# Gated graph network on eight cores: layers 0 to 3 on pairs of graphs, the last layer by graph

### What does this kernel compute?

```python
h = relu(layernorm(x))
A = (adj != 0)
for l in range(5):
    m = h @ weight[l]
    agg = einsum('bij,bid->bjd', A, m)
    gi, gh = agg @ w_ih.T + b_ih, h @ w_hh.T + b_hh
    i_r, i_z, i_n = split(gi, 3); h_r, h_z, h_n = split(gh, 3)
    r, z = sigmoid(i_r + h_r), sigmoid(i_z + h_z)
    n = tanh(i_n + r * h_n)
    h = (1 - z) * n + z * h
x = x + h * mask
h = relu(layernorm(x))
d = (adj.sum(-1) + 1e-5) ** -0.5
x = x + (d[:, None] * adj * d[None, :]) @ (h @ w) + bias
```

### Which lines change?

A unit is one layer of a pair of graphs (0, 1) or (2, 3) in layers 0 to 3, and one layer of one graph in the last: 8 wide units and 4 narrow ones. The two graphs lie side by side in tiles and PSUM banks of 512 columns; gate matmuls, gate functions, the sums of the GRU cell, `z * h` and the split of h work on a whole unit, while transposes, aggregation and their splits stay by graph. The banks of hn and in are single now, those of transposes and aggregation double; the candidate goes to an SBUF tile instead of back into PSUM. The weights are loaded on ScalarE's queue and x ahead of all adjacencies on SyncE's. The rest of u is taken from PSUM by VectorE, and ScalarE's copy of u falls away with GpSimd's rounding of it. The first normalization is all on VectorE. At the end graphs 0 and 1 have their rest of h2 and their result on GpSimd (before: 0 alone), the warm-up matmuls fall away, and those at the start are 12 instead of 6. The order of each engine is written out.

```diff
+    LAST = L - 1
+    units = [(l, g) for l in range(LAST) for g in ((0, 1), (2, 3))] + [(LAST, (c,)) for c in range(B)]
+    def cols(k):
+        graphs = units[k][1]
+        return slice(graphs[0] % 2 * N, (graphs[-1] % 2 + 1) * N)
...
+        r_g, z_g, rhn, zh, cand = (per(2, n, [P, 2 * N]) for n in ("r_g", "z_g", "rhn", "zh", "cand"))
+        ps_r, ps_z, ps_hn, ps_in = bank("ps_r"), bank("ps_z"), bank("ps_hn"), bank("ps_in")
+        ps_t, ps_p = [bank("ps_t0"), bank("ps_t1")], [bank("ps_p0"), bank("ps_p1")]
...
         def _(sp):
+            for c in range(B):
                 sp.dma_start(xs[c][:], x[c]).then_inc(in_x[c], 16)
+            for c in range(B):
                 sp.dma_start(adjs[c][:], adj[c]).then_inc(in_adj[c], 16)
...
+            def gate_h(o, q, k, stop):
+                o, hi, lo = o[:, cols(k)], h_hi[pair(k)][:, cols(k)], h_lo[pair(k)][:, cols(k)]
+                nc.tensor.matmul(o, tile(v_hi, q), hi, start=True, stop=False)
+                nc.tensor.matmul(o, tile(v_lo, q), hi, start=False, stop=False)
+                return nc.tensor.matmul(o, tile(v_hi, q), lo, start=False, stop=stop)
...
-            warm_up(6)
+            warm_up(12)
+            unite(0); flip(0, 0); flip(1, 0); gather_hi(0, 0); gather_lo(0, 0); unite(1); gather_hi(1, 0)
+            gather_lo(1, 0); r_h(0); flip(2, 0); hn(0); r_hi(0); flip(3, 0); r_lo(0); z_h(0); z_p(0)
+            gather_hi(2, 0); gather_lo(2, 0); new_p(0); gather_hi(3, 0); gather_lo(3, 0); r_h(1); z_h(1)
+            r_hi(1); r_lo(1); hn(1); z_p(1); flip(0, 1); flip(1, 1); new_p(1); gather_hi(0, 1); gather_hi(1, 1)
+            gather_lo(0, 1); gather_lo(1, 1); unite(2); r_h(2); r_hi(2); r_lo(2); hn(2); z_h(2); flip(3, 1)
...
+            act.dma_start(wr[:], w_recur).then_inc(in_recur, 16)
+            act.dma_start(wf[:], w_first).then_inc(in_first, 16)
+            act.dma_start(wm[:], w_rest).then_inc(in_rest, 16)
...
+            def new_h(k):
+                dve.wait_ge(zn_done[pair(k)], turn(k))
+                dve.wait_ge(zh_done[pair(k)], turn(k))
+                nc.vector.tensor_tensor(h[pair(k)][:, cols(k)], zh[pair(k)][:, cols(k)], cand[pair(k)][:, cols(k)],
+                                        ALU.subtract).then_inc(h_done[pair(k)], 1)
...
+            root1(0); v_low(); root1(1); join_h(0); join_h(1); old_part(0); at_low(3, 0); h_low(2); at_low(3, 1)
```

More of the change, by code:

```diff
@@ L33, in build, with pair, turn, half @@
     W3 = NQ * P
[L34 to L42, removed]
-    EPS = 1e-5
[L44 to L49, removed]
+    EPS = 1e-5
+    assert B == 4 and K == 2 and L == 5
+    LAST = L - 1
+    units = [(l, g) for l in range(LAST) for g in ((0, 1), (2, 3))] + [(LAST, (c,)) for c in range(B)]
+    def pair(k):
+        return units[k][1][0] // 2
+    def turn(k):
+        l, graphs = units[k]
+        return l + 1 + (graphs[0] % 2 if l == LAST else 0)
+    def cols(k):
+        graphs = units[k][1]
+        return slice(graphs[0] % 2 * N, (graphs[-1] % 2 + 1) * N)
+    def half(c):
+        return slice(c % 2 * N, (c % 2 + 1) * N)
     ctx = ExitStack()
@@ L66, in by_graph, with by_pair @@
             return [sem(f"{name}{c}") for c in range(B)]
+        def by_pair(name):
+            return [sem(f"{name}{q}") for q in range(B // 2)]
         ident = sb("ident", [P, P])
@@ L106, in build @@
         unread = per(B * K, "unread", [P, N])
[L109 to L119, removed]
+        mv1, ve1, inv1 = (per(2, n, s) for n, s in (("mv1_", [P, 2, 2 * K]), ("ve1_", [P, 2 * K]), ("inv1_", [P, 2 * K])))
+        h = per(2, "h", [P, 2 * N])
+        h_hi, h_lo = per(2, "h_hi", [P, 2 * N], F32R), per(2, "h_lo", [P, 2 * N], F32R)
+        p_hi, p_lo = per(2, "p_hi", [P, 2 * N], F32R), per(2, "p_lo", [P, 2 * N], F32R)
+        r_g, z_g, rhn, zh, cand = (per(2, n, [P, 2 * N]) for n in ("r_g", "z_g", "rhn", "zh", "cand"))
+        ps_r, ps_z, ps_hn, ps_in = bank("ps_r"), bank("ps_z"), bank("ps_hn"), bank("ps_in")
+        ps_t, ps_p = [bank("ps_t0"), bank("ps_t1")], [bank("ps_p0"), bank("ps_p1")]
+        u_bank = [ps_in, ps_z, ps_t[1], ps_t[1], ps_t[1]]
+        ps_y = [ps_hn, ps_hn, ps_in, ps_in]
         in_x, in_adj, in_adj_t = (by_graph(n) for n in ("in_x", "in_adj", "in_adj_t"))
@@ L150, in build @@
[L150 to L154, removed]
+        u_ready = sem("u_ready")
+        t_ready, p_ready, hend_ready, g_ready, y_ready = (
+            by_graph(n) for n in ("t_ready", "p_ready", "hend_ready", "g_ready", "y_ready"))
@@ L156, in tile @@
+        H2_LO = CENTERED + 1
+        G_LO = [SHIFT2 + 1, SHIFT2 + 1, H2_LO + 1, H2_LO + 1]
+        Y = [None, None, G_LO[2] + 1, G_LO[3] + 1]
+        H2 = 1
+        H2_HI = [2, 2, 1, 1]
+        G_HI = [v + 1 for v in H2_HI]
+        Y_SCALED = [v + 1 for v in G_HI]
         def tile(a, t):
@@ L183, in _ @@
                 sp.dma_start(adjts[c][:], adj_t[c]).then_inc(in_adj_t[c], 16)
-            for c in range(B):
-                sp.wait_ge(out_done[c], 1)
+            for c in (2, 0, 1, 3):
+                if c < 2:
+                    sp.wait_ge(y_by_pool[c], 1)
+                else:
+                    sp.wait_ge(end_by_dve[c], Y[c])
                 sp.dma_start(out[c], y[c][:]).then_inc(stored, 16)
@@ L191, in _, with warm_up @@
         def _(pe):
[L193 to L200, removed]
+            def warm_up(count):
                 for _ in range(count):
-                    nc.tensor.matmul(bank[:, 0:P], warm[:], warm[:], start=True, stop=True)
+                    nc.tensor.matmul(ps_p[0][:, 0:P], warm[:], warm[:], start=True, stop=True)
             def unite(l):
@@ L210, in unite @@
                     pe.wait_ge(in_rest, 16)
-                if l >= 3:
-                    pe.wait_ge(rhn_done, l - 2)
+                if l == 2:
+                    pe.wait_ge(t_lo[1], 2)
+                if l == 3:
+                    pe.wait_ge(t_lo[3], 2)
+                if l == 4:
+                    pe.wait_ge(t_lo[1], 3)
                 nc.tensor.matmul(u_bank[l][:, 0:W3], w, w_ih_t, start=True, stop=True).then_inc(u_ready, 1)
[L215 to L219, removed]
-                else:
[L221 to L228, removed]
-                for t in range(K):
-                    last = nc.tensor.transpose(tile(ps_t, t), tile(h[c] if layer[s] else h0[c], t), ident[:])
-                last.then_inc(t_ready, 1)
@@ L233, in aggregate, with flip @@
[L233 to L238, removed]
-                else:
-                    pe.wait_ge(nhi_first, c + 1)
-                    pe.wait_ge(edge_done, c + 1)
+            def flip(c, l):
+                if l == 0:
+                    pe.wait_ge(ident_done, 1)
+                    pe.wait_ge(norm1_by_dve[c], H0)
+                else:
+                    pe.wait_ge(h_done[c // 2], l)
+                if c >= 2:
+                    pe.wait_ge(t_lo[c - 2], l + 1)
+                elif l:
+                    pe.wait_ge(t_lo[c + 2], l)
+                if (c, l) == (3, 1):
+                    pe.wait_ge(u_lo_done, 3)
+                if (c, l) == (1, 2):
+                    pe.wait_ge(u_lo_done, 4)
+                if (c, l) == (3, 2):
+                    pe.wait_ge(u_lo_done, 5)
+                src = h[c // 2][:, half(c)] if l else h0[c][:]
+                for t in range(K):
+                    last = nc.tensor.transpose(tile(ps_t[c % 2], t), tile(src, t), ident[:])
+                last.then_inc(t_ready[c], 1)
@@ L242, in aggregate, with gather_hi @@
+            def gather_hi(c, l):
+                if l == 0:
+                    pe.wait_ge(nhi_first[c], 1)
+                    pe.wait_ge(edge_done[c], 1)
+                else:
+                    pe.wait_ge(t_hi[c], l + 1)
+                if c >= 2:
+                    pe.wait_ge(p_lo_done[c - 2], l + 1)
+                elif l:
+                    pe.wait_ge(p_lo_done[c + 2], l)
                 for i in range(K):
-                    nc.tensor.matmul(ps_p[:, 0:N], tile(n_hi[c], i), edge[c][:, i * N:(i + 1) * N],
+                    nc.tensor.matmul(ps_p[c % 2][:, 0:N], tile(n_hi[c], i), edge[c][:, i * N:(i + 1) * N],
@@ L321, in conv_g @@
-            def conv_g(c):
-                if c == 2:
-                    pe.wait_ge(r_done, STEPS)
-                if c == 3:
-                    pe.wait_ge(z_done, STEPS)
-                pe.wait_ge(h2_hi_done[c], 1)
-                pe.wait_ge(at_hi_done, c + 1)
-                pe.wait_ge(at_lo_done, K * (c + 1))
+                    for c in graphs:
+                        pe.wait_ge(t_hi[c], 1)
+                        pe.wait_ge(t_lo[c], 1)
+                else:
+                    pe.wait_ge(h_hi_done[pair(k)], turn(k) - 1)
+                    pe.wait_ge(h_lo_done[pair(k)], turn(k) - 1)
@@ new lines, in gate_h, with gate_p_hi @@
+            def gate_h(o, q, k, stop):
[3 more added lines that the diff above has]
+                return nc.tensor.matmul(o, tile(v_hi, q), lo, start=False, stop=stop)
```

(196 more changed lines are left out.)

691 lines of the change are left out of this document (182 added, 509 removed).

### What does the profiler show before the change?

One profiled execution on the slowest core, in us unless ns is written; L12 is line 12 of the kernel. 1 busy time (PEld: TensorE's weight loads), 2 busy tenths in 40 slices (PEclk: granted clock), 3 DMA queues, 4 the chain that ended last, 5 costly groups with the idle time before them and its releaser, 6 DMA issues.

```text
span 85.0 us, 1802 instructions; the slowest of 8 cores (84.0 to 85.0 us)
## 1 busy us (share of the span) xinstructions
PE 75.3 (89%) x572; PEld 71.4 (84%) x572; DVE 67.3 (79%) x206; ACT 58.7 (69%) x165; POOL 57.3 (67%) x88
## 2 busy tenths in 40 slices
PE   5931599999999999999999999999999997598960
PEld 5900576989999999999999999999999996597860
DVE  0330993797899779988998899878988888999790
ACT  6005350999887878998889888976876868475800
POOL 3212557098983999499798976799566697899400
PEclk9998555999999999999999999999999999999999
DMA  1989997000000000000000000000000000000033
GB/s 31 199 205 280 298 338 287 33 0 8 0 0 4 0 0 4 8 0 0 4 0 0 0 8 0 0 0 0 0 0 8 4 0 0 0 0 0 4 116 131
DMA packets 2889, 4.18 MB, mean 49 GB/s; under 512 B 320, under 2 KB 1600, under 8 KB 2880
## 3 DMA queue, kind: packets, MB, share of 16 engines
q1 hardware_dynamic: 2880, 4.07, 16.5%
HBM read 3.55 MB, written 0.52 MB: 48 GB/s over the span
## 4 chain that ended last, share of the span: by engine, by line
PE 75%; DVE 11%; DMA 7%; SPq 2%; issue 1%; DVEq 0%
DMA adjs<-adj 7%; PE ps_p L243 6%; PE ps_p L250 6%; PE ps_r L195 6%; PE ps_r L198 6%; PE ps_r L194 6%; PE ps_z L195 5%; PE ps_z L194 5%; PE ps_z L198 5%; PE ps_t L230 5%; PE ps_hn L213 3%; PE ps_hn L194 3%; PE ps_hn L195 3%; PE ps_hn L198 3%; PE ps_in L198 3%; PE ps_in L194 3%
## 5 line engine op out<-in xcount | busy, mean ns | idle before, releaser
L900 POOL TENSOR_TENSOR h_lo<-h,h_hi 128x256 fp32r<-128x256 f32 x16 | 11.9, 741 | 9.4 <-ACT h_hi L475 9.2
L910 POOL TENSOR_TENSOR zh<-z_g,h 128x256 f32<-128x256 f32 x20 | 15.2, 761 | 1.3 <-ACT z_g L465 1.3
L459 ACT ACTIVATE r_g<-ps_r,b_rz 128x256 f32<-128x256 f32 x20 | 9.5, 475 | 3.3 <-PE ps_r L198 3.2
L453 ACT ACTIVATE p_hi<-ps_p 128x256 fp32r<-128x256 f32 x20 | 7.7, 385 | 4.2 <-PE ps_p L250 4.2
L243 PE MATMUL ps_p<-edge,n_hi 128*128 128x256 f32 x40 | 8.4, 293 | 2.3 <-DVE edge L620 2.3
L471 ACT ACTIVATE ps_in<-ps_in,wr 128x256 f32<-128x256 f32 x20 | 9.0, 451 | 1.9 <-DVE ps_in L649 1.5
L662 DVE TENSOR_TENSOR h<-zh,ps_in 128x256 f32<-128x256 f32 x20 | 8.4, 421 | 2.4 <-POOL zh L910 1.8
L641 DVE SCALAR_TENSOR_TENSOR rhn<-ps_hn,wr,r_g 128x256 f32<-128x256 f32 x20 | 9.6, 478 | 0.0
L465 ACT ACTIVATE z_g<-ps_z,b_rz 128x256 f32<-128x256 f32 x20 | 9.4, 472 | 0.0
L655 DVE SCALAR_TENSOR_TENSOR ps_in<-z_g,ps_in 128x256 f32<-128x256 f32 x20 | 8.5, 423 | 1.2 <-ACT ps_in L471 1.2
L230 PE MATMUL ps_t<-ident,h 128*128 128x128 f32 x40 | 7.9, 279 | 1.6 <-DVE h L602 1.6
(11 more groups left out here) (150 smaller groups left out, 280.7 us busy)
## 6 DMA issues: line engine op xcount, KB each, us to landing
adjs<-adj SPq DMA_DIRECT2D x4, 256.0 KB, 6.4
adjts<-adj_t SPq DMA_DIRECT2D x4, 256.0 KB, 7.3
xs<-x SPq DMA_DIRECT2D x4, 128.0 KB, 4.8
out<-y SPq DMA_DIRECT2D x4, 128.0 KB, 1.7
wf<-w_first SPq DMA_DIRECT2D x1, 256.0 KB, 2.7
wm<-w_rest SPq DMA_DIRECT2D x1, 256.0 KB, 5.9
wt<-w_tail SPq DMA_DIRECT2D x1, 196.0 KB, 6.6
wr<-w_recur SPq DMA_DIRECT2D x1, 195.0 KB, 5.3
```

Source lines behind the costliest of these rows:

```text
L459: nc.scalar.activation(r_g[s % 2][:], ps_r[:, 0:N], ACT.Sigmoid, bias=b_rz[:, 0:1]).then_inc(r_done, 1)
L900: nc.gpsimd.tensor_tensor(h_lo[graph[s]][:], h[graph[s]][:], h_hi[graph[s]][:].bitcast(F32), ALU.subtract).then_inc(h_lo_done, 1)
L910: nc.gpsimd.tensor_tensor(zh[s % 2][:], z_g[s % 2][:], h[graph[s]][:], ALU.mult).then_inc(zh_done, 1)
```

### What were the times without the change?

| | |
|---|---|
| time, median of 3 runs | 87.16 us (87.09 to 87.31) |
| profiled execution: span of the slowest core | 85.0 us (cores 84.0 to 85.0) |
| PE busy | 75.3 us (89%), 572 matmul records |
| weight loads | 71.4 us (84%) |
| VectorE, ScalarE, GpSimd busy | 67.3, 58.7, 57.3 us |
| granted TensorE clock in 40 slices, tenths | 9998555999 and then 9 to the end |

### What happened to the run time?

Slower: a run takes 6.8% more time than it did.

The changed kernel takes 93.86 us (median; 92.99 to 94.56) against 87.23 us: a ratio of 1.068 (95% interval 1.062 to 1.073), so 6.6 us slower. Some executions of every kernel here run longer at a lower granted clock on some cores, and the ratios leave those out. The profiled execution took 92.99 us; its slowest core, core 4, spans 91.1 us (all cores 88.5 to 91.1).

The account below looks back on a forecast made before the run. TensorE was taken to bound the kernel from about 22 to 70 us. 87.2 - 3.2 (width) - 1 (start) + 0 (end) + 1 (stalls) = 84.0 us, range 80.5 to 88.0 us.

Parts of the forecast that it names:

- the end: After the last gate matmul: the same work in another split, so 0, give or take 1 us.
- The gain by width: Gate matmuls of layers 0 to 3: 144 of 512 columns replace 288, at 0.216 us each; 3.2 us less.
- if it is per column, nothing: Gate matmuls of layers 0 to 3: if the loss goes by column, widening gains nothing; no chance given.
- The start, 1 us off: Loads and first work: first adjacency hardly moves, later weight products (0.65 us each) leave the start; 1 us less.
- The stalls of the pairs, 1 us: In the layers: each pair's chain, 6.5 to 7 us, must fit behind the other's matmuls; 1 us more.
- The way to the other side that was named: Wide units: the pair's chain exceeds its cover by about 0.8 us in each of eight; 89 us; slower 0.24.

### Why was the prediction wrong?

The forecast was 84 us, 3.2 us faster; the kernel became 6.6 us slower, 93.86 us against 87.23. The sign was wrong, and three of its four terms.

**The main cause.** The largest single cause is the end, which the forecast had put at nothing: 2 to 2.5 us of the 6.6 come back when two of its points are undone. From the last gate matmul to the end of the span the changed kernel needs 16.9 us on its slowest core, the kernel before 13.8. TensorE waits there 1.6 us for the last h, and without the seven small matmuls that had stood among the first of the end, its granted clock on that core is 0.50 (1.2 GHz) from 77 us to its last matmul instead of 1.00 (2.4 GHz). With the seven put back the kernel took 92.0 us (a ratio of 1.053 to the kernel before, instead of 1.068). With the last h also ahead of graph 2's residual and statistics on VectorE, the wait was 0.5 us, the clock stayed at 1.00 on all cores, and it took 91.4 us (1.045; these two do not differ beyond their intervals). Taken out of the kernel before, the same seven matmuls cost it 1.3 us, 88.95 against 87.62.

The kernel by graph, given the change's loads, an end without warm-ups and a late last h, took 92.3 us, a ratio of 1.051 (1.044 to 1.058) against 1.068 (1.062 to 1.073) for the whole change. So much of the loss needs no pairs. The 1.5 us between the two are a net of what the pairs and the untested small parts of the change cost and what they spare, and the pairs bring no gain to set against the rest.

**The gain by width, 3.2 us, was not there.** The forecast took the 0.012 us by which a 256-column matmul exceeds its 0.107 us of cycles for a fixed part that width hides, and leaned on one pair of records of a 384-column fp32 product. The changed kernel's trace has 0.235 us for 512 columns: the cost goes by columns. With every 512-column matmul issued as two of 256 the kernel took 93.6 us, the same. The forecast had named this case ("if it is per column, nothing") and not weighed it. Two of 256 exceed one of 512 by no more than 0.005 us, so that 144 of them give at most 0.7 us. That the fp32 product took 0.65 us, near the 0.64 us of its cycles, was thus no sign of a gain by width: at 512 columns the gate matmuls, of the type fp32r, lose as much per column as at 256.

The Trainium skill, in "TensorE: Matmul & The Clock Gate", section "Back-to-back issue gap", gives an isolated spacing of N / 2.4 ns and a fixed 2.5 ns, which is 0.216 us at 512 columns, and says that a stream of matmuls was measured at 131 ns there. On the small fixed part this trace agrees; on the level it agrees with neither figure, and the measured 0.235 us decides.

**The start, 1 us off, came out otherwise.** Two assumptions failed. The first was that the adjacency hardly moves, since the same bytes are loaded: with the weights on a second queue and all x ahead, an adjacency takes 8.3 us to land instead of 6.4, and the first weights 6.1 instead of 2.7; this order alone made the kernel by graph 1.5 us slower. The second was that weight products are saved by leaving the start: three of them went into layers where TensorE has hardly any idle time, at 0.65 us each. What the start costs the kernel on pairs is not separated: after the fourth step it was 1.1 us ahead with 1.95 us of those products still to do, so some 0.9 us behind. With the old loads and VectorE's old order put back it was not faster (1.068 of the kernel before, as without) and, together with the end undone, slower (92.9 us against 91.4, and the loss arose before 27 us). That pairs need all four graphs early is the likely reason, not a tested one.

**The end, 0 give or take 1, holds the main cause.** The forecast took it for the same work in another split. That left out the removed warm-up matmuls, which had kept the clock (1.3 us in the kernel before), and the longer wait for the last h. The removal stood in the change as described. The stretch behind the last gate matmul grew by 3.1 us, of which about 1 us is there with the clock at 1.00 too.

**The stalls of the pairs, 1 us, were the right mechanism and too small.** Only two pairs alternate, and TensorE's starts lie 2.2 us behind their spacings in the layers, against 0.1 us before; 0.9 us of this is in the last layer, by single graphs, where the forecast had looked for none. The wide operations were mostly priced well (0.69 to 0.72 us, 1.3 us on GpSimd; one on VectorE took 0.93 us). The way to the other side that was named, a chain longer than its cover, is thus a part of the loss, some 2 us by this trace, and not its main cause; the 89 us that it was to lead to lay below the measured time too.

**What stays open.** Of the 4 us that remain with the end undone, the trace places some 3 us before the last gate matmul (at 74.5 us on its slowest core, 71.2 us in the kernel before) and 1 us behind it (14.7 us to the end of the span against 13.8, at a clock of 1.00). The 3 us are about the sum of the start, 0.9 us, and of the stalls, 2.1 us more than before. This is read from the traces; no run removed the stalls. The runs give two partial prices, 1.5 us for the loads in a kernel by graph and a net 1.5 us for pairs against no pairs; how they add up in the kernel on pairs is not shown.

### What carries over to other kernels?

Before forecasting a gain from wider matmuls, compare the spacing at two widths of the same type and clock: a loss that scales with the columns can't be hidden. Ask of every small matmul that a change removes whether it kept the clock where TensorE waits; the granted clock of the end, per core, answers it, and the slowest of eight cores pays. A load order belongs to an order of work: what delayed steps by graph fitted pairs of graphs.

### What did the runs show of the hardware?

At the full granted clock a column of an fp32r matmul cost 0.46 ns (0.235 us for 512), 10% over a cycle of 2.4 GHz, while at 1.2 GHz it was one cycle (0.43 us for 512, 0.21 us for 256). The fp32 weight product has no such loss: its two records took 1.28 us at 1.2 GHz and 0.65 us at 2.4 GHz. Why is not shown.

The fall of the clock in the end differs between cores that do the same work: in one execution of the changed kernel the stretch from 78 to 82 us had 1.00 on four cores, 0.50 to 0.68 on the other four, with spans of 88.5 to 88.9 us and 88.7 to 91.1 us.

Four 128-column normalizations took 1.09 us together on VectorE at 9.5 us and 2.06 us at 13.3 us. At 13.3 us the first of the four alone took 1.29 us: it ended as a GpSimd sum of 1.27 us ended that had begun just before it.

```profile
9.54 1.09 DVE L532 TENSOR_SCALAR h<-xs,mv,inv 128x128 f32<-128x128 f32 x4
...
13.21 1.27 POOL L731 TENSOR_TENSOR h<-h_hi,h_lo 128x512 f32<-128x512 f32 x1
13.28 1.29 DVE L532 TENSOR_SCALAR h<-xs,mv,inv 128x128 f32<-128x128 f32 x1 [0.42 <-POOL inv L698]
```

The Trainium skill, in "SBUF — State Buffer", section "SBUF: two separate sides", says that a GpSimd operation and a VectorE operation in a two-port mode, or one with two inputs in SBUF beside a GpSimd operation that reads SBUF, hold a shared port pair by turns, each for a whole instruction. The rows agree with it; that the normalization is such an operation is not shown, and no run here tested it.
